# A third buffer for the residual in the attention stage, with its loads issued sooner

### What is the reference?

```python
def reference(x, w_qkv, w_dw, w_pw, w_proj, weight, bias):     # x: (8, 256, 64, 64) float32
    x = x + attention(group_norm(x))
    return x + conv3x3(group_norm(x))

def attention(x):                     # linear attention, 32 heads of 8
    qkv = conv1x1(x, w_qkv)
    agg = grouped_conv1x1(depthwise_conv5x5(qkv, w_dw), w_pw)
    q, k, v = split(concat(qkv, agg))
    q, k, v = relu(q), relu(k), append_ones(v)
    out = q @ (k.T @ v)
    return conv1x1(out[..., :-1] / (out[..., -1:] + EPS), w_proj)
```

### What does the change do?

XR has three tiles in place of two, and chunk n uses tile n mod 3; its two signals per tile count 3, 3 and 2 uses per image. The loads of chunks 0 to 2 are issued before the last grid store of the image's own body. The load of chunk n from 3 on is issued in half step 2n (before: 2n+1), and waits for the store of chunk n-3 (before: n-2).

```diff
@@ -143,7 +143,7 @@
         G = [sb(f"G{i}", [128, GRIDS], f32) for i in range(3)]
         RF = sb("RF", [128, 2, NPIX], f32)
         TV = [sb(f"TV{i}", [128, 2 * 4 * 130], f16) for i in range(2)]
-        XR = [sb(f"XR{i}", [128, 2, CHUNK], f32) for i in range(2)]
+        XR = [sb(f"XR{i}", [128, 2, CHUNK], f32) for i in range(3)]
         zero = sb("zero", [128, 1], f32)
         A = normalised_attention_tiles(sb, 1)
         N = group_norm_tiles(sb)
@@ -190,8 +190,9 @@
         den_full, den_read, rd_done, rx_done = (signal(n, NCH) for n in ("den_full", "den_read", "rd_done", "rx_done"))
         rb_full, qf_done = signal("rb_full", 16), signal("qf_done", 16)
         qh_done, ql_done, o_full, o_done = (signal(n, 16) for n in ("qh_done", "ql_done", "o_full", "o_done"))
-        xr_in = [signal(f"xr_in{i}", NCH // 2, 16) for i in range(2)]
-        xr_out = [signal(f"xr_out{i}", NCH // 2, 16) for i in range(2)]
+        XR_USES = (3, 3, 2)
+        xr_in = [signal(f"xr_in{i}", n, 16) for i, n in enumerate(XR_USES)]
+        xr_out = [signal(f"xr_out{i}", n, 16) for i, n in enumerate(XR_USES)]
 
 
 
@@ -263,16 +264,16 @@
                             .then_inc(g_stored[T % 3].sem, 16)
 
                 def load_xr(b, n):
-                    sp.wait_ge(xr_out[n % 2].sem, xr_out[n % 2].at(b, n // 2 - 1))
-                    sp.dma_start(XR[n % 2][:], dview(K.xp, b * (C * NPIX) + n * CHUNK,
+                    sp.wait_ge(xr_out[n % 3].sem, xr_out[n % 3].at(b, n // 3 - 1))
+                    sp.dma_start(XR[n % 3][:], dview(K.xp, b * (C * NPIX) + n * CHUNK,
                                                     (NPIX, 128), (128 * NPIX, 2), (1, CHUNK)))\
-                        .then_inc(xr_in[n % 2].sem, 16)
+                        .then_inc(xr_in[n % 3].sem, 16)
 
                 def store_o(b, n):
                     sp.wait_ge(o_done.sem, o_done.at(b, 2 * n + 1))
                     sp.dma_start(dview(K.x1a, b * (C * NPIX) + n * CHUNK,
-                                       (NPIX, 128), (128 * NPIX, 2), (1, CHUNK)), XR[n % 2][:])\
-                        .then_inc(xr_out[n % 2].sem, 16)
+                                       (NPIX, 128), (128 * NPIX, 2), (1, CHUNK)), XR[n % 3][:])\
+                        .then_inc(xr_out[n % 3].sem, 16)
 
                 def store_kernels(t):
                     sp.wait_ge(padded.sem, padded.at(0, t))
@@ -309,7 +310,7 @@
                     s = i // 2
                     if i % 2 and s >= 2:
                         store_o(b, s - 2)
-                    if i % 2 and s < NCH:
+                    if i % 2 == 0 and 3 <= s < NCH:
                         load_xr(b, s)
 
                 def body(sp, b, attends, more):
@@ -332,6 +333,9 @@
                         if i % NCH == NCH - 1:
                             store_grid(b, i // NCH)
                     for T in range(3, 6):
+                        if T == 5:
+                            for n in range(3):
+                                load_xr(b, n)
                         store_grid(b, T)
 
                 images(sp, first, body, attend)
@@ -339,8 +343,8 @@
                     sp.wait_ge(s.sem, s.at(NB - 1, n - 1))
                 for s in pad_stored:
                     sp.wait_ge(s.sem, s.at(0, 3 * BLK - 1))
-                for s in xr_out:
-                    sp.wait_ge(s.sem, s.at(NB - 1, NCH // 2 - 1))
+                for s, n in zip(xr_out, XR_USES):
+                    sp.wait_ge(s.sem, s.at(NB - 1, n - 1))
 
             @block.gpsimd
             def _(pool):
@@ -681,11 +685,11 @@
                             .then_inc(qf_done.sem, 1)
 
                 def add_x(b, n):
-                    dve.wait_ge(xr_in[n % 2].sem, xr_in[n % 2].at(b, n // 2))
+                    dve.wait_ge(xr_in[n % 3].sem, xr_in[n % 3].at(b, n // 3))
                     for mt in range(2):
                         dve.wait_ge(o_full.sem, o_full.at(b, 2 * n + mt))
-                        nc.vector.scalar_tensor_tensor(XR[n % 2][:, mt, :], ps(("o", n, mt))[:], 1.0 / (SQ * S0),
-                                                       XR[n % 2][:, mt, :], ALU.mult, ALU.add).then_inc(o_done.sem, 1)
+                        nc.vector.scalar_tensor_tensor(XR[n % 3][:, mt, :], ps(("o", n, mt))[:], 1.0 / (SQ * S0),
+                                                       XR[n % 3][:, mt, :], ALU.mult, ALU.add).then_inc(o_done.sem, 1)
 
                 def first(dve):
                     links[:] = -1, 0
```

### What did one profiled run look like?

How to read it: one execution, slowest core, us unless ns; L and a number is a source line. 1 busy time by engine, 2 the same in 40 slices (tenths; PEclk the granted TensorE clock), 3 DMA queues, 4 the chain that set the end, 5 groups by cost and what they waited for, 6 DMA issues and landing times. The chain is left out here.

```text
span 3098.9 us, 70753 instructions
## 1 busy us (share of the span) xinstructions
PE 2875.3 (93%) x28192; PEld 1902.3 (61%) x28192; DVE 2239.4 (72%) x3341; ACT 1476.2 (48%) x2166; POOL 1413.1 (46%) x907
## 2 busy tenths in 40 slices
PE   5999999999999996999999999999969999999999
PEld 2666565656566664777777777777744544554554
DVE  5665665657566645888898989888578777877773
ACT  5636454555545443565656565655434323332230
POOL 8423131314040403876776777766355434344340
PEclk9999999999999997999999999999979999999999
DMA  7684756666666537777777777777343433343331
GB/s 227 223 259 138 213 163 185 182 193 190 183 184 176 164 131 201 166 171 164 171 170 165 171 164 170 165 166 169 92 154 103 137 117 123 119 141 130 116 116 68
DMA packets 287995, 499.00 MB, mean 161 GB/s; under 512 B 16945, under 2 KB 192177, under 8 KB 275377
## 3 DMA queue, kind: packets, MB, share of 16 engines
q1 hardware_dynamic: 287664, 494.31, 58.0%
HBM read 268.67 MB, written 225.57 MB: 159 GB/s over the span
## 5 line engine op out<-in xcount | busy, mean ns | idle before, releaser
L1864 PE MATMUL bank<-o_XQ,o_w 128*128 128x512 f16 x2304 | 517.4, 383 | 4.2 <-POOL o_XQ L1487 3.9
L1091 POOL TENSOR_TENSOR c_Xq<-c_Pq,c_Xq 128x1088 f16<-128x1088 f32 x128 | 352.6, 2776 | 154.2 <-ACT c_Xq L1112 154.2
L1091 POOL TENSOR_TENSOR c_Xv<-c_Pv,c_Xv 128x1088 f16<-128x1088 f32 x128 | 346.6, 2738 | 128.5 <-ACT c_Xv L1112 128.5
L1864 PEld LDWEIGHTS bank<-o_XQ,o_w 128*128 128x128 f16 x2304 | 225.1, 98 | 273.8 <-issue 9.8
L415 POOL TENSOR_TENSOR d_qhl<-d_qf,d_qhl 128x512 f16<-128x512 f32 x128 | 145.6, 1159 | 368.1 <-ACT d_qhl L502 368.1
L118 PE MATMUL bank<-d_XH,d_wqh 128*128 128x512 f16 x768 | 292.8, 381 | 20.2 <-issue 10.3
L118 PE MATMUL bank<-c_W5k,c_Xk 128*128 128x128 f16 (+1 forms) x2048 | 277.2, 207 | 26.6 <-DVE c_Xk L1165 20.1
L1165 DVE TENSOR_TENSOR c_Xk<-c_Pk,c_Xk 128x1088 f16<-128x1088 f32 x128 | 298.6, 2334 | 0.1
L119 PE MATMUL bank<-d_XH,d_wql 128*128 128x512 f16 x768 | 292.8, 381 | 0.0
L120 PE MATMUL bank<-d_XL,d_wqh 128*128 128x512 f16 x768 | 292.6, 381 | 0.0
L118 PE MATMUL bank<-c_W5v,c_Xv 128*128 128x128 f16 (+1 forms) x2048 | 277.8, 207 | 14.7 <-issue 14.7
(11 more groups left out here) (183 smaller groups left out, 8320.8 us busy)
## 6 DMA issues: line engine op xcount, KB each, us to landing
grids<-d_G SPq DMA_DIRECT2D x64, 1156.0 KB, 10.1
grids<-d_G SPq DMA_DIRECT2D x16, 2312.0 KB, 11.2
c_Pk<-grids SPq DMA_DIRECT2D x32, 1156.0 KB, 8.9
c_Pv<-grids SPq DMA_DIRECT2D x32, 1156.0 KB, 8.6
c_Pq<-grids SPq DMA_DIRECT2D x32, 1156.0 KB, 10.5
d_X<-xp SPq DMA_DIRECT2D x32, 1024.0 KB, 13.0
d_XR<-xp SPq DMA_DIRECT2D x64, 512.0 KB, 4.3
x1a<-d_XR SPq DMA_DIRECT2D x64, 512.0 KB, 6.0
```

The costliest lines, as they stand in the source:

```text
L1091: pool.tensor_tensor(rows_of_blocks(kind, odd, i, 1), grid_rows(kind, odd, i), rows_of_blocks(kind, odd, i, 0), ALU.subtract).then_inc(spl ...
L1864: ins = nc.tensor.matmul(ps(("c", i))[:], w1[:, tap * 2 + kt, mt * 128:(mt + 1) * 128], view(XQ[par], kt * PADW * PADW + (8 * n + tap // 3 ...
```

### How long did it take before?

| | us |
|---|---|
| median of 3 runs | 3094.04 |
| lowest and highest | 3090.94, 3103.84 |
| the profiled execution, its own time | 3100.67 |
| span of its trace | 3098.9 |
| TensorE (PE) matmul busy | 2875.3 (93%) |
| VectorE (DVE) busy | 2239.4 (72%) |
| ScalarE (ACT) busy | 1476.2 (48%) |
| GpSimd (POOL) busy | 1413.1 (46%) |
| first stage | about the first 1215 us |

### What was expected?

TensorE was taken to set the first stage's pace; 10 to 13 us regained there plus 3 to 4 us in the last image made about 14 us off 3094, so 3080 us, 8 in 10 between 3070 and 3092.

### Faster or slower?

Run time went down by 0.58%.

| | before | after | ratio, 95% interval |
|---|---|---|---|
| first comparison, median of 5 and 5 runs, us | 3090.94 | 3077.51 | 0.9942 [0.9916, 0.9967] |
| second comparison, median of 7 and 4 runs, us | 3104.9 | 3076.47 | 0.9903 [0.9881, 0.9926] |
| the profiled executions, us | 3100.67 | 3084.75 | |
| span of the trace, us | 3098.9 | 3083.0 | |
| first to last addition into XR, us | 1049.1 | 1023.7 | |

The kernel is faster, by 0.6% in the first comparison and by 1.0% in the second. The kernel before scatters more (3090.16 to 3111.83 us over both) than the kernel after (3069.74 to 3084.75 us): between the two comparisons its median moved by 14.0 us, that of the kernel after by 1.0 us.

What follows compares the result with a forecast made beforehand.

Steps and rivals of the forecast that it cites:

- most of VectorE's 81.1 us of waiting is off TensorE's path: First stage: VectorE idled 81.1 us for loads of x, but TensorE waited only 14.1 us behind the additions into XR.
- the 25.0 us for the split of transposed v: First stage, 170 to 1140 us: called TensorE's largest single wait, 25.0 us, and untouched by the change.
- TensorE would get back 10 to 13 of the 13.5 us: First stage, 170 to 1140 us: of 13.5 us idle released by additions into XR, TensorE regains about 10 to 13.
- the price of a pause: First stage: TensorE's gain was counted from its idle time behind additions into XR, 13.5 us.
- the last image gives 3 to 4 us: Last image, no projections to hide under: VectorE waited 6.7 us for x in two places; 3 to 4 us counted.
- the lead of a whole step: Loads of x start a step sooner, covering much of some 10 us for store and load; nearly every wait goes.
- the first three loads: Loads of x for chunks 0 to 2: claimed to have landed before their image's attention begins; no size given.
- SyncE's waiting in order: SyncE's queue: load n+3 ahead of the next image's loads, behind a grid store, may delay both; near 3112 us.
- The total: Whole kernel: about 14 us of 3094, or 0.45%, giving 3080 us.

### Why was the prediction right, and where its sum was not?

The forecast was 3080 us, 14 us less than the 3094 us known then. Measured were 3077.51 us against 3090.94 us, 13.4 us less (ratio 0.9942), and 28.4 us less in a second comparison (3076.47 against 3104.9 us, ratio 0.9903). The forecast held a change within 0.5% more likely (0.58) than a gain above it (0.38); both comparisons gave the gain.

**The main cause.** In five of the eight images VectorE came 7 to 9 us late with the addition of x to the fifth of the image's eight chunks (chunk 4, counted from 0). SyncE issued the load of that chunk's x only after the store of chunk 2 had landed, and that store stood in SyncE's queue behind a 2.3 MB store of projections (the grid store). TensorE waited behind VectorE's additions for 13.5 us between 170 and 1140 us. In one image whose copies were followed, the change issues that load 17.7 us sooner and the grid store 10.9 us sooner, and the wait is gone. Two runs show it from both sides. With two tiles and every load in its old place, moving the grid store alone behind the last load of x gave a ratio of 0.9892 to before, with 13.2 us of VectorE's waits for x in place of 81.1 us, and took 20.1 us off the stretch between the first and the last addition of x. With three tiles, and SyncE made to wait for the landing of the stores of chunks 0, 1 and 2 as before, the time was 3093.24 us against 3100.27 us for the kernel before, ratio 0.997, and TensorE waited 12.8 us again.

**That most of VectorE's 81.1 us of waiting is off TensorE's path: right,** and the runs give the measure. In five pairs TensorE's pause is VectorE's wait for chunk 4 less 5.42 to 5.44 us. A run that put back a milder sequence had VectorE wait 15.0 us in six pieces, none above 5.8 us; TensorE paused for 0.3 us, and no time was lost. One row was misread there: the 25.0 us for the split of transposed v were called TensorE's largest single wait, but are 30 waits of 1.2 us at most. The longest single one, 3.6 us, was behind an addition of x.

**That TensorE would get back 10 to 13 of the 13.5 us: mis-sized.** All of it came back, and more with it. Four of the pauses were followed by a stretch at half clock, 1.2 GHz, of 6 to 8 matmuls at 0.43 in place of 0.22 us, 1.4 to 1.7 us each or some 6.3 us; and 2.3 us of TensorE's waiting at the group mean, which needs VectorE's statistics, went too. That is 13.5 + 6.3 + 2.3 = 22.1 us: the same matmul (the 5950th, behind the last of these images) starts at 964.9 us before and at 942.2 us after, 22.7 us sooner. The step that failed is the price of a pause, which was taken at its own length.

**That the last image gives 3 to 4 us: right.** It took 38.0 us before and 34.7 us after from its first to its last addition of x. This part is the third tile's: with two tiles and the grid store moved it took 38.8 us.

**That the lead of a whole step is what helps, and the first three loads with it: only in part.** With the third tile alone, all loads in their old half steps and none early, the kernel took 3076.29 us beside 3076.47 us for the whole change. With a third tile SyncE's waits fall on stores that have landed: it waited 7.2 us for them between 170 and 1120 us, against 248.2 us before. The earlier issue adds nothing measurable.

**That SyncE's waiting in order could cost the gain: it was the cause of the loss before.** The forecast saw it as a danger of the new order, with 3112 us. In the old order it held the first grid store back until it stood right ahead of chunk 2's store.

**The total agreed partly by luck.** The stretch between the first and the last addition of x shortened by 25.4 us in the first pair of traces, not by 14. In the same pair the rest of the kernel, which the change leaves as it was, took 8.7 us longer. Over eight traces of six kernels that rest took 1884.1 to 1895.9 us; what makes it longer or shorter wasn't settled. In the second comparison the gain was twice the forecast.

### What carries over to other kernels?

When one queue issues loads and stores in program order, look at what stands between a store and the load that waits for its landing: one large copy there delays everything behind the wait, and moving that copy can bring as much as another buffer. Price a late transfer by what goes beyond the slack of the bottleneck engine (here TensorE's 5.4 us before it felt VectorE's wait), not by the waits of the engine that receives it. A pause of TensorE can cost more than its length; look at the granted clock right behind it.

### What did the runs show that was not expected?

Between 170 and 1120 us the granted clock fell to half (1.2 GHz) in four stretches in the first trace of the kernel before, in one in its second, in four with three tiles and SyncE's three waits put back, and in none of the five traces in which VectorE never waited more than 5.8 us at a time for x. Each fall came about the end of a pause of TensorE of 2.0 to 3.6 us, but not every such pause had one: of the eleven of 2.0 us and more in these three traces, nine did. The two without were 2.57 and 2.17 us, both in the second trace of before.

The wait for one late chunk of x reached TensorE at two places, at the output matmuls and, through VectorE's statistics, at the group mean; the shares differed between two traces of the same kernel (13.5 and 2.3 us, 7.8 and 9.1 us).
